# A graph layer with sorted slot gathers: aligned rows, coefficients picked with the node, empty rows skipped, second-half stores issued at once

## The chip, the cores and the metric

The kernel runs on one core of one Trainium2 chip. The metric is the device time of the whole program in microseconds (us); lower is better.

## The reference

`x` is 2048 x 128, `adj` is 2048 x 2048 (below called A), W is 128 x 128, a is 1 x 256, all float32.

```python
h  = max(layernorm(x), 0)
XW = h @ W
s_col = XW @ a[0, :128];  s_row = XW @ a[0, 128:]
den = exp(leaky_relu(s_row[:, None] + s_col[None, :], 0.01))
num = A @ den
att = where(num != 0, den / num, 0)
out = x + A @ (att @ XW)
```

Each entry of `den` is one of two products of a row factor and a column factor, by the sign of the sum. So the kernel sorts the columns by score and lays the rows of A-transposed out by where a row changes sign; the product A @ den then becomes a product with rows gathered in that order.

## The kernel before, in words

P is 128, N is 2048, T = 16 tiles of 128 nodes, H = 1024 columns of A-transposed in one half.

**Front.** SyncE loads the 16 row tiles of A into a ring of four SBUF slots (`ring`). TensorE transposes each (`turn_adj`), ScalarE copies the result into `big` (`copy_turned`). Beside it the layer norm, XW, the scores, and a sort of the column scores by counting (VectorE compares, TensorE counts). TensorE then makes, of small matmuls, the sorted weights and the place of each node.

**Scratch in memory.** `adj_t0` and `adj_t1` are DRAM tensors for the two halves of A-transposed. Each has one zero row at index 0, 2048 node rows from index 1, and 32 carry rows (sums over nodes for each block). A row has HX = H + 2 = 1026 floats, 4104 bytes: the last two floats are the node's coefficients gp and -p. `store_piece(h, k)` on SyncE writes two tiles (1026 KB) of half h; eight pieces make a half. The first half's stores are issued when tile 7 of A is copied, the second half's when tile 15 is copied, and there piece k also waits until 2k slot steps have been multiplied.

**Slots.** A block is 128 sorted columns. A node belongs to one block. A slot step has 126 places for nodes of one block and two for its carry rows; there are S = 32 slot steps in a half, STEPS = 64 in all. In step g, `gather(g)` on GpSimd fetches 128 rows of `adj_t` into one of eight half slots of `ring` by the indices `slot_idx[:, s]`; `den(g)` on ScalarE makes the 128 x 128 factor `den_now` with the two coefficients that came with the gathered rows as scale and bias; `slots(g)` on TensorE multiplies the two (two matmuls of 512 columns, each recorded as two); `add(g)` on VectorE adds the result into `big`. An unused place has index 0 and fetches the zero row. Worked out from the inputs of the reference, the 16 blocks hold 1385, 290, 119, 86, 61, 44, 21, 14, 5, 6, 5, 5, 5, 2, 0 and 0 nodes, so that steps 0 to 12 of a half have all 128 places in use (one of them 127), step 13 has 38 nodes, steps 14 to 20 have 119, 86, 61, 44, 21, 14 and 5, the others 6 or fewer, and steps 28 to 31 none.

**Order around the change.** GpSimd issues gathers in order; `gather(g)` waits until step g-8 is multiplied, the first eight until their ring slot is transposed away (steps 6 and 7: tile 15). The first gather also waits for `slot_idx`, for all eight stores of the first half, and for the four stores of the first carry rows (`store_carries(0, ..)`). On TensorE tile 15 is transposed after step 2 (`H1_TURN`), and in steps 5 to 12 the second half's carries are summed (`carries`, L471). ScalarE stores them after step 14 and waits for their landing in step 15, ahead of `inverse(0)`. Block e of a half is finished (`scale` and `att` on VectorE, `inverse` on ScalarE) in the steps after its last slot, and `product(e)` on TensorE first comes after step 21. When all 64 steps are done, `final` multiplies with the stored rows of A-transposed, reloaded by SyncE, and writes the result.

Of the kernel before, what the change touches and what calls it, by code (L numbers as in the profile page):

```python
# [34 lines left out]
def build_gnn(nc, x, adj, w, a, out):  # L35
# [26 lines left out]
    DEN_LEAD = 3  # L62
# [6 lines left out]
    HX = H + 2  # L69
    ROWS = 1 + N + 2 * T  # L70
    FIRST_CARRY = 1 + N

    H1_TURN = {2: T - 1}
# [19 lines left out]
    with ExitStack() as ctx:  # L93
# [5 lines left out]

        adj_t = [nc.dram_tensor(f"adj_t{h}", (ROWS, HX), F32, kind="Internal").ap() for h in range(2)]  # L100
        adj_t_rows = [v[1:1 + N, :].rearrange("(t p) i -> p t i", p=P) for v in adj_t]
# [3 lines left out]

        big = sb("big", [P, T, 2 * HX])
        ring = sb("ring", [P, RING, 2 * HX])
# [5 lines left out]

        half_slots = [ring[:, k // 2, k % 2 * HX:(k % 2 + 1) * HX] for k in range(HALF_RING)]

        def half_of(h, t, first=0, n=H):
            return big[:, t, h * HX + first:h * HX + first + n]

        x_sb = reg_w[:, :].rearrange("p (t f) -> p t f", f=P)
        lo_hot = reg_w[:, :].rearrange("p (t r) -> p t r", r=P)  # L120
        pick_row = reg_sq[:, 0:T * P // 2].bitcast(BF16).rearrange("p (t r) -> p t r", r=P)
        pick_lo, pick_hi = [reg_sq[:, T * P // 2 + k * T * S // 2:T * P // 2 + (k + 1) * T * S // 2].bitcast(BF16).rearrange(
            "p (t s) -> p t s", s=S) for k in range(2)]
# [9 lines left out]
        def temp(*shape):  # L133
# [14 lines left out]
        w_aug = sb("w_aug", [P, FA])  # L148
# [3 lines left out]
        node = sb("node", [P, T])  # L152
        prow = sb("prow", [P, 1])
        prow_one = sb("prow_one", [P, 1])
        row_flag = sb("row_flag", [P, 4])
        carry_consts = sb("carry_consts", [2 * T, 2])
# [4 lines left out]
        gp_nat = sb("gp_nat", [P, T])  # L161
        w_nat = sb("w_nat", [P, T])
        w_sorted = sb("w_sorted", [P, T])
# [23 lines left out]
        in_step = den_now[:, 2:4, :].rearrange("p a b -> p (a b)").bitcast(BF16).rearrange("p (a b) -> p a b", b=S)  # L187

        before_short, ones_wide = [den_now[:, 0, k * P // 2:(k + 1) * P // 2].bitcast(BF16) for k in range(2)]
        no_row = den_now[0:6, 2:4, :].rearrange("p a b -> p (a b)")[:, 0:HX // 6]  # L190
# [3 lines left out]
        sort_in = reg_sq[:, 3 * N // 4:N].rearrange("p (t n) -> p t n", n=2 * T)  # L194
# [12 lines left out]
        names = """ld_x ld_w ld_a ident_zero consts tri_ok zeros_ok w_turned w_turned_sb wa_done wa_sb std_ok var_ok  # L207
            norm_ok h_turned h_sb xw_done xw_sb col_done row_done col_sb row_sb adj_turned adj_sb dve_step compared_ok
            later_counted max_ok top_spread shift_ok nat_ok exps_ok row_exp_ok values_ok w_clamped xw_stored xw_ok rank_ok lo_ok lo_square_ok
            lo_hot_ok sort_in_ok sorted_done sorted_ok node_sorted_ok w_inv_ok goes_on_ok bound_in_ok bound_done in_block_done place_done  # L210
            shorts_ok consts_ok consts_stored member_ok hit_ok weights_ok carry_done carry_sb_ok pick_ok pick_done slots_ok w_bc_done w_bc_ok den_ok num_done num_added
# [3 lines left out]
        (ld_x, ld_w, ld_a, ident_zero, consts, tri_ok, zeros_ok, w_turned, w_turned_sb, wa_done, wa_sb, std_ok, var_ok,  # L215
         norm_ok, h_turned, h_sb, xw_done, xw_sb, col_done, row_done, col_sb, row_sb, adj_turned, adj_sb, dve_step,
         compared_ok, later_counted, max_ok, top_spread, shift_ok, nat_ok, exps_ok, row_exp_ok, values_ok, w_clamped,
         xw_stored, xw_ok, rank_ok, lo_ok, lo_square_ok, lo_hot_ok, sort_in_ok, sorted_done, sorted_ok, node_sorted_ok, w_inv_ok, goes_on_ok, bound_in_ok,
         bound_done, in_block_done, place_done, shorts_ok, consts_ok, consts_stored, member_ok, hit_ok, weights_ok, carry_done, carry_sb_ok, pick_ok, pick_done, slots_ok, w_bc_done,
# [16 lines left out]
        def _(sp):  # L236
# [10 lines left out]
            def store_piece(h, k):  # L247
                t = k * PIECE_T
                sp.dma_start(adj_t_rows[h][:, t:t + PIECE_T, :],  # L249
                             big[:, t:t + PIECE_T, h * HX:(h + 1) * HX]).then_inc(adj_t_stored[h], 16)  # L250

            sp.wait_ge(adj_sb, T // 2 * C)
            sp.wait_ge(values_ok, 4)
# [6 lines left out]
            for k in range(PIECES):  # L260
                if k:

                    sp.wait_ge(num_done, 2 * k * HC)
                store_piece(1, k)

            def reload(h, t):
                sp.dma_start(half_of(h, t), adj_t[h][1 + t * P:1 + (t + 1) * P, 0:H]).then_inc(reloaded[h][t], 16)
# [21 lines left out]
        def _(pool):  # L289
# [8 lines left out]
            for t, base, step, mult in ((iota_row, 0, 1, 0), (iota_low, -P, 1, 0), (iota_step, 0, 1, 0),  # L298
                                        (iota_tile, 0, P, 0), (iota_one, 1, 1, 0), (node, 0, P, 1), (prow, 0, 0, 1),
                                        (prow_one, 1, 0, 1)):  # L300
# [8 lines left out]
            pool.wait_ge(w_clamped, 1)  # L309
            pool.wait_ge(hit_ok, 1)  # L310
            for k, v in enumerate((w_nat, node)):
                nc.gpsimd.tensor_tensor(sort_in[:, :, k * T:(k + 1) * T], wide[:, 0:T, :],
                                        v[:].unsqueeze(2).broadcast_to((P, T, T)), ALU.mult).then_inc(sort_in_ok, 1)
# [6 lines left out]
            def gather(g):  # L320
# [7 lines left out]
                if g == S:  # L328
# [4 lines left out]
                    in_offset=bass.IndirectOffsetOnAxis(ap=slot_idx[:, s:s + 1], axis=0)).then_inc(gathered[k], 16)  # L333
# [14 lines left out]
        def _(pe):  # L348
# [147 lines left out]
            for c in range(C):  # L496
                if c == 1:
                    pe.wait_ge(carry_sb_ok, 1)
                if c >= 2:
                    pe.wait_ge(w_bc_ok, c - 1)  # L500
# [506 lines left out]
```

## Time and profile before

| | |
|---|---|
| median of 3 runs | 390.33 us (389.86 to 391.07) |
| the profiled execution's own time | 389.18 us |
| its span | 387.4 us, so 1.8 us lie around the span |
| TensorE busy | 322.6 us, 83% |
| VectorE, ScalarE, GpSimd busy | 218.9, 190.2, 89.2 us |
| mean granted TensorE clock | 0.944 of full |
| moved by DMA | 89.85 MB |

The busy share of TensorE is a mean over stages: in some it never stops, in others it waits for rows. What an edit is worth is read in its own stage.

### The profile page before, as it was taken

The numbers are of one execution on the slowest core, as the hardware profiler recorded it, in microseconds if no ns is written. First come the engines' busy times: TensorE is split into PE (matmuls) and PEld (weight loads), VectorE is DVE, ScalarE is ACT, GpSimd is POOL, SyncE is SP. The second block draws the span as 40 slices with busy tenths as digits, with TensorE's granted clock in tenths as the row PEclk, the third lists the DMA queues.
The fourth block names the chain that finished last, engine by engine and source line by source line (L and its number), as shares of the span: only waits on it lengthen the run. The fifth ranks groups of instructions, "written<-read, shape, count | busy, mean of one in ns | idle before, by whom it ended". The sixth has DMA issues, their size and how long they took to land.

```text
span 387.4 us, 4565 instructions
## 1 busy us (share of the span) xinstructions
PE 322.6 (83%) x1435; PEld 164.8 (43%) x1435; DVE 218.9 (57%) x328; ACT 190.2 (49%) x291; POOL 89.2 (23%) x100
## 2 busy tenths in 40 slices
PE   7999879940494885549999999999989969998995
PEld 2797866840241322113444444443434334443442
DVE  3979689400051333436899999999999970001011
ACT  1628978110240112129998878849999960001100
POOL 2000001001536433433577443434100000000000
PEclk9999998885598999996999999999999989999998
DMA  7957999999749999993789988887584711113012
GB/s 265 415 196 269 376 386 259 239 214 227 280 172 307 293 315 322 346 335 138 253 291 329 304 298 298 296 281 266 180 311 134 245 55 54 56 54 108 0 51 57
DMA packets 26899, 89.85 MB, mean 232 GB/s; under 512 B 2670, under 2 KB 7164, under 8 KB 24828
## 3 DMA queue, kind: packets, MB, share of 16 engines
q1 hardware_dynamic: 16644, 54.63, 44.6%
q0 software_dynamic: 9728, 34.67, 27.1%
q10 hardware_dynamic: 504, 0.27, 0.3%
q8 instruction: 11, 0.18, 0.2%
q14 instruction: 12, 0.10, 0.1%
HBM read 70.39 MB, written 19.18 MB: 231 GB/s over the span
## 4 chain that ended last, share of the span: by engine, by line
PE 57%; DMA 25%; DVE 6%; ACT 4%; issue 3%; SPq 2%; ACTq 1%; POOL 0%; DVEq 0%; POOLq 0%
PE ps L520 22%; PE ps L551 15%; PE ps L531 13%; DMA ring<-adj_t,slot_idx 13%; DMA adj_t<-big 9%; PE ps L358 3%; SPq L249 2%; ACT big L610 2%; DMA adj_t<-reg_sq 2%; DMA reg_w<-in_x 2%; DVE big L928 1%; DVE reg_w L779 1%; PE ps L403 1%; PE ps L412 1%; PE ps L420 1%
## 5 line engine op out<-in xcount | busy, mean ns | idle before, releaser
L520 PE MATMUL ps<-ring,den_now 128*128 128x512 f32 x256 | 127.4, 629 | 46.1 <-ACT den_now L686 43.2
L928 DVE SCALAR_TENSOR_TENSOR big<-big,goes_on,ps 128x1024 f32 x64 | 81.8, 1278 | 77.8 <-PE ps L520 77.5
L520 PEld LDWEIGHTS ps<-ring,den_now 128*128 128x128 f32 x256 | 47.2, 198 | 118.1 <-issue 83.7
L331 POOL DMA_INDIRECT ring<-adj_t,slot_idx x64 | 65.0, 1015 | 128.3 <-PE ps L520 79.1
L686 ACT ACTIVATE den_now<-reg_w,ring 128x128 f32 x64 | 30.8, 485 | 73.7 <-DMA ring<-adj_t,slot_idx 50.6
L551 PE MATMUL ps<-big,row_bc 128*128 128x512 f32 x128 | 58.0, 608 | 5.0 <-issue 3.7
L531 PE MATMUL ps<-big,table 128*128 128x512 f32 x128 | 60.0, 592 | 0.0
L945 DVE TENSOR_TENSOR big<-reg_n,reg_sq 128x1024 f32<-128x1024 f32 x32 | 39.1, 1221 | 7.0 <-ACT reg_sq L704 7.0
L937 DVE SCALAR_TENSOR_TENSOR reg_n<-row_bc,w_inv,big 128x1024 f32<-128x1024 f32 x32 | 41.0, 1282 | 1.5
L700 ACT ACTIVATE reg_sq<-big 128x1024 f32<-128x1024 f32 x32 | 33.7, 1052 | 16.0 <-DVE big L945 10.8
L551 PEld LDWEIGHTS ps<-big,row_bc 128*128 128x128 f32 x128 | 24.5, 194 | 36.0 <-issue 34.4
L531 PEld LDWEIGHTS ps<-big,table 128*128 128x128 f32 x128 | 24.2, 189 | 30.8 <-issue 30.8
L702 ACT ACTIVATE reg_sq<-reg_sq,eps_col 128x1024 f32<-128x1024 f32 x32 | 36.8, 1149 | 1.0
L610 ACT COPY big<-ps 128x512 f32<-128x512 f32 x64 | 32.6, 612 | 9.0 <-PE ps L358 8.9
L704 ACT ACTIVATE reg_sq<-reg_sq 128x1024 f32<-128x1024 f32 x32 | 33.8, 1057 | 1.0
L358 PE MATMUL ps<-ident,ring 128*128 128x128 f32 x256 | 32.4, 280 | 1.9 <-ACT big L610 1.5
L358 PEld LDWEIGHTS ps<-ident,ring 128*128 128x128 f32 x256 | 29.0, 144 | 3.7 <-issue 2.7
L952 DVE TENSOR_TENSOR row_bc<-ps,p_nat 128x1024 f32<-128x1024 f32 x2 | 2.4, 1222 | 33.6 <-PE ps L540 33.6
L316 POOL DMA_INDIRECT table<-xw_dram,node_sorted x16 | 20.1, 1259 | 4.9 <-issue 4.9
L984 DVE TENSOR_TENSOR ring<-ps,ring 128x512 f32<-128x512 f32 x4 | 2.8, 692 | 28.0 <-PE ps L562 28.0
L710 ACT COPY ring<-ps 128x512 f32<-128x512 f32 x2 | 1.2, 586 | 33.0 <-PE ps L531 33.0
L471 PE MATMUL ps<-big,reg_n 128*32 128x256 f32 x256 | 16.3, 382 | 1.2 <-issue 1.2
(167 smaller groups left out, 187.1 us busy)
## 6 DMA issues: line engine op xcount, KB each, us to landing
adj_t<-big SPq DMA_DIRECT2D x16, 1026.0 KB, 18.7
ring<-in_adj SPq DMA_DIRECT2D x16, 1024.0 KB, 6.9
big<-adj_t SPq DMA_DIRECT2D x32, 512.0 KB, 5.6
xw_dram<-table SPq DMA_DIRECT2D x1, 1024.0 KB, 31.2
ring<-adj_t,slot_idx POOLq DMA_INDIRECT x64, 6.7
out<-ring SPq DMA_DIRECT2D x4, 256.0 KB, 2.3
table<-xw_dram,node_sorted POOLq DMA_INDIRECT x16, 13.3
adj_t<-den_now ACTq DMA_DIRECT2D x4, 32.0 KB, 9.9
```

The lines of the kernel that those rows point to most:

```text
L331: nc.gpsimd.indirect_dma_start(out=half_slots[k], out_offset=None, in_=adj_t[h], in_offset=bass.IndirectOffsetOnAxis(ap=slot_idx[:, s:s + ...
L358: last = nc.tensor.transpose(ps[:, C + g, k * P:(k + 1) * P], ring[:, r % RING, t * P:(t + 1) * P], ident[:])
L520: nc.tensor.matmul(ps[:, b + c, :], den_now[:, k, :], half_slots[k][:, c * CH:(c + 1) * CH], start=True, stop=True).then_inc(num_done, 1)
L531: nc.tensor.matmul(ps[:, C + h * HC + c, :], table[:, J, 0:FO], half_of(h, J, c * CH, CH), start=(J == 0), stop=(J == T - 1), skip_group_c ...
L551: last = nc.tensor.matmul(ps[:, c, :], att_sum[:, t, :], half_of(c // HC, t, c % HC * CH, CH), start=(t == 0), stop=(t == T - 1))
L610: nc.scalar.copy(big[:, g * G:(g + 1) * G, first:first + P], ps[:, C + g, :].rearrange("p (k i) -> p k i", k=G)).then_inc(adj_sb, 1)
L700: nc.scalar.activation(sq, half_of(h, J), ACT.Square).then_inc(squared, 1)
L702: nc.scalar.activation(sq, sq, ACT.Ln, bias=eps_col[:, 1:2]).then_inc(logged, 1)
L704: nc.scalar.activation(sq, sq, ACT.Exp, scale=-1.0).then_inc(recip_ok, 1)
L928: V.scalar_tensor_tensor(out=part, in0=part, scalar=goes_on[:, s:s + 1], in1=ps[:, b:b + HC, :].rearrange("p b n -> p (b n)"), op0=ALU.mul ...
L937: V.scalar_tensor_tensor(out=scaled[e % 2], in0=row_bc[:, h * H:(h + 1) * H], scalar=w_inv[:, J:J + 1], in1=half_of(h, J), op0=ALU.max, op ...
L945: V.tensor_tensor(half_of(h, J), scaled[e % 2], squares[e % 2], ALU.mult).then_inc(att_ok, 1)
```

## The change

- Rows are 1024 floats, 4096 bytes, and start at multiples of 4096 bytes: the coefficients and the zero row are gone from `adj_t`, and with them four small stores at the start and four small copies on ScalarE.
- The coefficients of each slot come from the matmul that picks the node (`pick_step` has three parts: the node, gp and p), into `slot_gp` and `slot_np` in SBUF. `den(g)` takes them from there and does not wait for the gather. ScalarE runs five steps ahead (DEN_LEAD) and not three.
- An unused place gets an index beyond the tensor; the gather is given a bound and leaves such rows out. The half slot keeps what it held, with a coefficient of zero.
- `store_piece(1, k)` does not wait for slot steps.
- Tile 15 is transposed after step 0 and not after step 2; tile 13 ahead of the block bounds; the last two quarters of the sorted weights are spread in steps 1 and 2; the sort runs in three bf16 parts, and the sorted node numbers are made apart.

```diff
     HALF_RING = 2 * RING
-    DEN_LEAD = 3
+    DEN_LEAD = 5
...
-    HX = H + 2
-    ROWS = 1 + N + 2 * T
-    FIRST_CARRY = 1 + N
-
-    H1_TURN = {2: T - 1}
+    SKIP = 4 * N
+    WSORT = 3
+
+    H1_TURN = {0: T - 1}
+    W_BC_AT = {1: 2, 2: 3}
...
-        adj_t = [nc.dram_tensor(f"adj_t{h}", (ROWS, HX), F32, kind="Internal").ap() for h in range(2)]
+        adj_t = [nc.dram_tensor(f"adj_t{h}", (N + 2 * T, H), F32, kind="Internal").ap() for h in range(2)]
...
             sp.wait_ge(adj_sb, T * C)
             for k in range(PIECES):
-                if k:
-
-                    sp.wait_ge(num_done, 2 * k * HC)
                 store_piece(1, k)
...
             pool.wait_ge(w_clamped, 1)
+            nc.gpsimd.tensor_copy(w_split[:, 0, :], w_nat[:]).then_inc(w_part_ok, 1)
...
                 nc.gpsimd.indirect_dma_start(
                     out=half_slots[k], out_offset=None, in_=adj_t[h],
-                    in_offset=bass.IndirectOffsetOnAxis(ap=slot_idx[:, s:s + 1], axis=0)).then_inc(gathered[k], 16)
+                    in_offset=bass.IndirectOffsetOnAxis(ap=slot_idx[:, s:s + 1], axis=0),
+                    bounds_check=N + 2 * T - 1, oob_is_err=False).then_inc(gathered[k], 16)
...
             pe.wait_ge(pick_ok, 4)
             for t in range(T):
-                for k, v in enumerate((pick_lo, pick_hi)):
-                    last = nc.tensor.matmul(ps[:, 3, 0:S], pick_row[:, t, :], v[:, t, :],
-                                            start=(t == 0 and k == 0), stop=(t == T - 1 and k == 1))
+                last = nc.tensor.matmul(ps[:, 3, 0:3 * S], pick_row[:, t, :], pick_step[:, t, :],
+                                        start=(t == 0), stop=(t == T - 1))
...
-            for r in range(4, T - 3):
+            for r in range(4, T - 2):
                 copy_turned(r)
                 if r == EXPS_AFTER:
                     exponentials()
-                if r == ROW_EXP_AFTER:
-                    row_exponentials()
...
-                act.wait_ge(gathered[k], 16 * (g // HALF_RING + 1))
+                if g == G:
+                    act.wait_ge(w_bc_ok, 2)
+                if g == 2 * G:
+                    act.wait_ge(w_bc_ok, 3)
+                if g == 3 * G:
+                    act.wait_ge(w_bc_ok, 4)
                 J = nc.scalar.value_load(block_int[0:1, s:s + 1], min_val=0, max_val=T - 1)
                 nc.scalar.activation(den_now[:, k, :], w_bc[:, bass.ds(J * P, P)], ACT.Relu,
-                                     bias=half_slots[k][:, H + 1:HX], scale=half_slots[k][:, H:H + 1]).then_inc(den_ok, 1)
+                                     bias=slot_np[:, s:s + 1], scale=slot_gp[:, s:s + 1]).then_inc(den_ok, 1)
...
+            for f, v in enumerate((node_skip[:], gp_nat[:], p_nat[:])):
+                V.tensor_tensor(pick_step[:, :, f * S:(f + 1) * S], in_step, by_tile(v, S),
+                                ALU.mult).then_inc(pick_ok, 1)
...
-            V.tensor_tensor(slot_idx[:], block_of[:], ps[:, 3, 0:S], ALU.add).then_inc(slots_ok, 1)
+            V.tensor_tensor(slot_idx[:], block_of[:], ps[:, 3, 0:S], ALU.subtract).then_inc(slots_ok, 1)
```

Where it moves instructions, two places matter. The first is TensorE from the sums of the first carries (L471 before, L486 after) to the first slot steps (L520 and L541; two rows' matmuls are one step). L358 and L373 are the transposes of a tile of A. Before:

```order
61 L471 MATMUL ps<-big,reg_n 32x256 x64
62 L485 MATMUL ps<-reg_sq,reg_w 128x32 x16
63 L491 MATMUL ps<-reg_sq 128x32 x32
64 L502 MATMUL ps<-ident,w_sorted 128x128 x16
65 L358 MATMUL ps<-ident,ring 128x128 x16
66 L520 MATMUL ps<-ring,den_now 128x512 x6
67 L358 MATMUL ps<-ident,ring 128x128 x16
68 L520 MATMUL ps<-ring,den_now 128x512 x6
69 L471 MATMUL ps<-big,reg_n 32x256 x8
```

In the changed kernel the same stretch reads so (L511 spreads the sorted weights, L522 makes the sorted nodes):

```order
61 L486 MATMUL ps<-big,reg_n 32x256 x64
62 L500 MATMUL ps<-reg_sq,reg_w 128x48 x16
63 L505 MATMUL ps<-reg_sq,ring 128x96 x16
64 L511 MATMUL ps<-ident,w_sorted 128x128 x4
65 L522 MATMUL ps<-reg_w 128x16 x32
66 L511 MATMUL ps<-ident,w_sorted 128x128 x4
67 L373 MATMUL ps<-ident,ring 128x128 x16
68 L541 MATMUL ps<-ring,den_now 128x512 x2
69 L373 MATMUL ps<-ident,ring 128x128 x16
70 L541 MATMUL ps<-ring,den_now 128x512 x2
71 L511 MATMUL ps<-ident,w_sorted 128x128 x4
72 L541 MATMUL ps<-ring,den_now 128x512 x2
```

The transposes of tile 15 stand behind one step where they stood behind three, and half of the weight spreading stands among the steps. The second place is ScalarE at the first carries and the first factors. Before (L664 and L667 copy and store the carries, L685 and L686 are `den`):

```order
27 L610 COPY big<-ps 128x4x128 x4
28 L664 COPY den_now<-ps 128x256
29 L667 DMA adj_t<-den_now 32x256 x4
30 L672 COPY w_sorted<-ps 128x16
31 L675 COPY reg_w<-ps 128x512 x4
32 L685 TENSOR_LOAD block_int
33 L685 ISA x2
34 L686 ISA
35 L686 ACTIVATE den_now<-reg_w,ring 128x128
```

In the changed kernel the carries are stored at the same place, after the row exponentials (L659), and the factor no longer reads `ring`:

```order
19 L659 ACTIVATE row_bc<-row_bc,shift 128x2048
20 L678 COPY den_now<-ps 128x256
21 L681 DMA adj_t<-den_now 32x256 x4
22 L687 COPY reg_w<-ps 128x512
23 L702 TENSOR_LOAD block_int
24 L702 ISA x2
25 L703 ISA
26 L703 ACTIVATE den_now<-reg_w,slot_np,slot_gp 128x128
```

What moved: one of four weight copies stands ahead of the first factor, and the factor's operands come from small SBUF tiles.

## Rows read from the trace of the kernel before

**Rows 1.** Each engine's busy time in stretches of the span, clock, DMA share, GB/s.
```profile
36.00:54.00 18.00, 15.83 (x231) 15.38 (x229) 14.05 (x45) 17.53 (x40) 0.36 (x1) 1.00 0.99 382
76.00:90.00 14.00, 5.94 (x44) 5.70 (x43) 0.00 (x0) 2.34 (x4) 0.00 (x0) 0.74 1.10 209
124.00:164.00 40.00, 29.10 (x156) 10.27 (x154) 13.92 (x11) 5.81 (x13) 15.72 (x17) 0.98 1.05 319
181.80:262.00 80.20, 80.13 (x183) 33.59 (x184) 73.26 (x62) 65.04 (x90) 42.47 (x37) 1.00 0.85 292
262.00:309.00 47.00, 44.73 (x107) 18.36 (x105) 45.75 (x40) 45.15 (x51) 5.64 (x6) 1.00 0.66 227
309.00:387.40 78.40, 68.98 (x173) 30.96 (x172) 12.44 (x13) 10.92 (x13) 0.00 (x0) 0.96 0.19 57
```

**Rows 2.** The chain that ended last, by time: start, duration, what.
```profile
59.96 34.94 DMA adj_t<-big
...
95.88 4.63 DMA ring<-adj_t,slot_idx
...
102.22 7.05 PE ps L520 x12
109.27 1.75 PE ps L358 x16
...
137.00 27.02 DMA ring<-adj_t,slot_idx
...
166.81 6.34 DMA adj_t<-reg_sq
173.23 0.28 ACTq L685
...
181.79 1.96 PE ps L520 x4
```

**Rows 3.** Who waited for whom on TensorE, 95.9 to 181.8: total, times, longest.
```profile
PE ps L520 <- ACT den_now L686: 43.2, 14, 20.3
PE ps L520 <- DVE big L928: 0.6, 1, 0.6
```

**Rows 4.** DMA queues and issues, 60 to 92: packets, MB, share; median us to landing.
```profile
q1 hardware_dynamic: 1960, 7.14, 108.3%
...
adj_t<-den_now ACTq DMA_DIRECT2D x4, 32.0 KB, 9.9
```

**Rows 5.** GB/s in 40 slices of the stretch 90 to 97.
```profile
GB/s 352 446 375 387 270 211 120 132 185 167 111 138 97 32 149 182 158 185 205 222 269 345 348 328 348 345 348 339 328 290 275 231 249 228 214 187 141 79 41 47
```

**Rows 6.** DMA queues, 124 to 164; q0 holds the gathers, q1 the stores.
```profile
q0 software_dynamic: 1896, 6.62, 54.7%
q1 hardware_dynamic: 1579, 6.09, 49.9%
```

**Rows 7.** Instructions by time: start, duration, engine, what, idle before.
```profile
111.29 0.94 POOL L331 DMA_INDIRECT ring<-adj_t,slot_idx  x1 [8.01 <-PE ps L358]
...
122.89 3.43 PE L520 MATMUL ps<-ring,den_now 128*128 128x512 f32 x4 [5.54 <-ACT den_now L686]
...
147.02 1.98 PE L520 MATMUL ps<-ring,den_now 128*128 128x512 f32 x4 [1.44 <-ACT den_now L686]
...
165.51 1.74 ACTq L667 DMA_DIRECT2D adj_t<-reg_sq  x4
```

**Rows 8.** The gathers: count, ns min/median/max, first and last start.
```profile
L331 POOL DMA_INDIRECT ring<-adj_t,slot_idx x64: 932/937/1605, 95.9 to 276.8; - x64
```

**Rows 9.** The small work of the front: chain pieces, then instructions by time.
```profile
38.59 0.22 ACT big L637
38.81 0.12 ACT big L638
...
65.94 2.35 DVE L895 TENSOR_TENSOR reg_sq<-reg_n,den_now 128x1024 bf16<-128x1024 f32 x2
...
70.38 3.76 PE L485 MATMUL ps<-reg_sq,reg_w 128*128 128x32 f32 x32
...
73.97 0.98 PE L491 MATMUL ps<-reg_sq 128*128 128x32 bf16 x32
...
75.06 0.19 DVE L914 TENSOR_TENSOR slot_idx<-block_of,ps 128x32 uint32<-128x32 f32 x1 [2.65 <-PE ps L491]
```

More of the change, by code:

```diff
@@ L112, in build_gnn @@
         table = sb("table", [P, T, FA])
-        half_slots = [ring[:, k // 2, k % 2 * HX:(k % 2 + 1) * HX] for k in range(HALF_RING)]
+        half_slots = [ring[:, k // 2, k % 2 * H:(k % 2 + 1) * H] for k in range(HALF_RING)]
         def half_of(h, t, first=0, n=H):
-            return big[:, t, h * HX + first:h * HX + first + n]
+            return big[:, t, h * H + first:h * H + first + n]
         x_sb = reg_w[:, :].rearrange("p (t f) -> p t f", f=P)
[L120 to L123, printed above, removed]
+        lo_square = reg_w[:, 0:N // 2].bitcast(BF16).rearrange("p (t r) -> p t r", r=P)
+        node_in = reg_w[:, CH:CH + T * T].bitcast(BF16).rearrange("p (k t n) -> p k t n", t=T, n=T)
+        lo_hot = reg_w[:, N // 2:N].bitcast(BF16).rearrange("p (t r) -> p t r", r=P)
+        pick_step = reg_sq[:, 0:3 * T * S].rearrange("p (t n) -> p t n", n=3 * S)
+        pick_row = ring[:, 0, :].rearrange("p (t r) -> p t r", r=P)
         w_bc = reg_w
@@ L505, in _ @@
                 last.then_inc(w_bc_done, 1)
+            pe.wait_ge(sorted_ok, 1)
+            spread_w(0, 2)
+            pe.wait_ge(node_in_ok, 2)
+            pe.wait_ge(slots_ok, 3)
+            for t in range(T):
+                for k in range(2):
+                    last = nc.tensor.matmul(ps[:, 3, 0:T], lo_hot[:, t, :], node_in[:, k, t, :],
+                                            start=(t == 0 and k == 0), stop=(t == T - 1 and k == 1))
+            last.then_inc(node_done, 1)
+            pe.wait_ge(carry_sb_ok, 1)
+            spread_w(1, 0)
             turn_adj(T - 2)
@@ L635, in exponentials @@
                 act.wait_ge(exps_ok, 3)
-                for h in range(2):
-                    nc.scalar.copy(big[:, :, h * HX + H], gp_nat[:]).then_inc(values_ok, 1)
-                    nc.scalar.mul(big[:, :, h * HX + H + 1], p_nat[:], -1.0).then_inc(values_ok, 1)
+                nc.scalar.mul(neg_gp[:], gp_nat[:], -1.0).then_inc(exps_ok, 1)
             def row_exponentials():
@@ L710, in copy_sums @@
                     nc.scalar.copy(sum_t[h][:, c * CH:(c + 1) * CH], ps[:, C + h * HC + c, :]).then_inc(sum_t_part, 1)
-            act.wait_ge(slots_ok, 1)
-            act.wait_ge(w_bc_ok, C)
+            act.wait_ge(slots_ok, 3)
+            copy_w(0, 2)
+            act.wait_ge(w_bc_ok, 1)
+            for g in range(G):
+                den(g)
+            copy_w(1, 0)
+            copy_turned(T - 2)
+            for g in range(G, DEN_LEAD):
+                den(g)
             act.wait_ge(sorted_ok, 1)
-            for g in range(DEN_LEAD):
-                den(g)
-            copy_turned(T - 2)
             e = 0
@@ L888, in _ @@
             loose(V.scalar_tensor_tensor(out=place, in0=node_step, scalar=-float(R), in1=place, op0=ALU.mult, op1=ALU.add))
[L889 removed]
             link(V.tensor_tensor(in_step, by_tile(node_step, S), by_block(iota_step[:], T), ALU.is_equal))
[L891 to L898 removed]
+            for f, v in enumerate((node_skip[:], gp_nat[:], p_nat[:])):
+                V.tensor_tensor(pick_step[:, :, f * S:(f + 1) * S], in_step, by_tile(v, S),
+                                ALU.mult).then_inc(pick_ok, 1)
+            dve.wait_ge(adj_turned, (T - 3) * C)
+            V.tensor_tensor(pick_row, by_tile(place, P), by_block(iota_row, T), ALU.is_equal).then_inc(pick_ok, 1)
+            dve.wait_ge(sorted_done, 1)
+            V.tensor_reduce(w_sorted[:], ps[:, 1, 0:WSORT * T].rearrange("p (k n) -> p n k", n=T), AX_X,
+                            ALU.add).then_inc(sorted_ok, 1)
+            dve.wait_ge(sort_in_ok, WSORT)
+            dve.wait_ge(node_in_ok, 2)
             link(V.tensor_tensor(wide[:, :, 0:T - 1], by_block(last_step[:, 0:T - 1], S), by_tile(iota_step[:], T - 1),
```

162 lines of the change are left out of this document (85 added, 77 removed).

## The prediction

> **What bounds the kernel now.** The stretches of the span show three regimes [rows 1]. From 181.8 to 262 TensorE is busy 80.13 of 80.20 us; from 262 to 309 TensorE (44.7) and VectorE (45.8 of 47 us) share the bound; from 309 to the end the last products fill 69 of 78 us. Nothing in these 205.6 us waits for a gather, a store or a factor. So the question lies ahead of 181.8 us, and there TensorE is idle much of the time: 14.0 us at 76 to 90 hold 5.9 of its work, 40 us at 124 to 164 hold 29.1.
>
> The chain shows why [rows 2]. One piece of 34.94 us is the last store of the first half: it lands at 94.9, and the first gather starts at 95.88. Then the chain is gathers, one piece 27.02 us long, and at 166.81 the stores of the second carries (6.34), which ScalarE waits for ahead of the first `inverse`. The table of waits for 95.9 to 181.8 has 43.2 us of TensorE waiting for the factor of L686 [rows 3]; but that factor itself waits for the gather, so the gather is what counts. In 124 to 164 the 16 DMA engines are full (share 1.05, 319 GB/s) [rows 1], about half of it gathers and half stores of the second half [rows 6]. The stretch is bound by DMA, and TensorE is at full clock there (0.98).
>
> Which steps is that? Counting L520 rows, step 0 starts at 102.22, step 6 at 122.89, step 12 at 147.02, step 21 at 181.79 [rows 2, 7]. Steps 6 to 12 take 24.1 / 6 = 4.0 us each. The work of one is 1.98 us [rows 7].
>
> **The change part by part**, in order of time, against the profiled execution's own 389.2 us (1.1 under the median).
>
> *Front.* The value copies leave ScalarE's chain (0.55 us) for one of about 0.1 [rows 9]. I cost it at nothing: the loads of A behind it run at 382 GB/s with DMA share 0.99 [rows 1] and set when the stores begin. The new small work: the sort has one bf16 pass (before 3.76 us [rows 9]), the pick grows from 0.98 us of bf16 to float32 with 96 columns. The nearest row is the float32 sort, 3.76. `pick_row` is float32 (before 2.35 us [rows 9]); two more parts of some 0.7 each. VectorE now waits for the sort before its step table. Together the indices come 0 to 3 us after the 75.06 of before [rows 9], and weights and factors by about 82. All of it lies under the stores until 94.9; were that cover gone, it would set a floor near 83.
>
> *Aligned rows, first half.* In 60 to 92 q1 moves 7.14 MB in 32 us, 223 GB/s [rows 4]. The half is 8.4 MB, 37.7 us at that pace, from about 57.3 to 95.0. What aligned stores cost, no row shows directly. Bounds: 223 GB/s (no gain) and the 382 GB/s of the aligned loads [rows 1], which gives 22.0 us. The nearest row is `xw_dram`, an aligned store of 512-byte rows that comes right behind: 328 to 348 GB/s for eight slices, then less [rows 5]. I take 300 GB/s: 28.0 us, landing at 85.3, first gather at 86.2 in place of 95.9: **-9.7 us**. At the loads' pace another gate holds: the carry rows, issued to 72.2, take 9.9 us to land [rows 4], first gather about 83 (-12.9). With no gain 0.
>
> The Trainium skill (DMA: Bandwidth & Descriptors, "How a descriptor splits into AXI transactions") says that a descriptor is cut into 256-byte transactions and that one not starting at a multiple of 256 fetches and pays for the bytes below it. By that rule alone a 4104-byte row costs a few per cent more than 4096, the first gather would be 1 to 2 us earlier, and the total about 370. The row shows 223 against 382 GB/s, a gap that such a rule does not fill.
>
> *Steps 0 to 6.* Before, gather 0 lands at 100.51 and TensorE starts at 102.22 [rows 2], since the factor comes between: 1.6 us saved. Gather 6 starts at 111.29, 15.4 us after gather 0, as it needs tile 15 transposed, which stands behind step 2. Now: landing +4.7, a first step of 3.4 (half clock, as at 122.89 [rows 7]), transposes 1.75 [rows 2], issue: +10.5. So everything from step 6 on comes **-4.9 us** relative to gather 0 (the 1.6 included). The stores of the second half begin earlier by as much. ScalarE's copies and the two weight spreads lie in TensorE's wait for gather 6, over 5 us [rows 7].
>
> *Stores at once.* Issuing them together costs and gains nothing by itself: in 124 to 164 q1 is never short of stores though held back [rows 6]. DMA does the same work; gathers and stores go on sharing. Steps 7 to 12 still have 128 rows each, so skipping gives nothing there. I keep the pace of 4.0, and for aligned rows take **-2 us** (0 if they bring nothing; 6 steps at 4.0 falling to 3.3 would be -4).
>
> *Skipped rows.* From step 12 to step 21 the kernel before takes 34.8 us (147.02 to 181.79) [rows 2, 7]. Steps 13 to 21 now have 40, 121, 88, 63, 46, 23, 16, 7 and 8 rows, 412 in place of 1152. At the pace of before (4.0 / 128 = 0.031 us a row) that is 12.9 us; TensorE needs 9 x 1.98 = 17.8. What is late next is the chain of the second carries: they are summed right after step 12 (+3), copied 0.35, issued 1.74 [rows 7], landed 6.3 (up to 9.9) [rows 2, 4], and from there to step 21 it was 181.79 - 173.23 = 8.6 (`inverse`, `att`, `add`). Sum 20.0 to 23.6; I take 21.0: **-13.8 us**.
>
> *After step 21.* 205.6 us, unchanged: the second half's gathers had time already. GpSimd must issue two gathers and one small gather in three issues of some 0.94 plus gaps of 0.3 [rows 8], 3.7 us, for each two steps and one product of 5.3.
>
> Sum: -9.7 - 4.9 - 2 - 13.8 = -30.4; 389.2 - 30.4 = 358.8, say **359 us**.
>
> **The rivals.**
> - *Alignment brings nothing.* 223 GB/s is what writes of this size get. For it: the stretch 76 to 90 holds 209 GB/s at a full DMA share. Against: `xw_dram`'s slices at 345. Then -4.9 - 13.8: **370 to 372**.
> - *Rows beyond the bound are not cheaper,* or the later steps wait for something else. The gathers keep their pace until the stores end. Then -9.7 - 4.9 - 2: **372 to 373**.
> - *The bounded gather is dear on GpSimd.* No row shows one. A plain one takes 0.94 us, and the gaps are 0.3. The last gather starts at 276.8 [rows 8], 180.9 after the first; the steps end at 309. With d more for each, the last starts at 86.2 + 64 x (1.24 + d) + 16 x 1.25 = 185.6 + 64d, and the steps end some 7 us later. That is later than 309 from d = 1.8 us, and with d = 2.5 about 44 us: **about 430, slower**. Against it: the rest of the instruction is unchanged.
> - *Rows at a pitch of 4096 bytes strike the same part of the memory together.* If stores fell to half the present pace, 37.7 us would be 75, on either half: first gather at 133, total about **410 or more**; it turns to slower once the first stores take some 18 us longer. Against: A itself has rows at 8192-byte pitch and loads at 382 GB/s. The Trainium skill (DMA: Bandwidth & Descriptors, "Latency and other measured facts") reports such a fall for row pitches from 2 MiB on; no run here shows one.
>
> **How the numbers follow.** About 0.3% (1.2 us) is what a measurement of this kernel can tell from no change. Forecast 0.64 (its own range 351 to 366); alignment brings nothing 0.20; rows not cheaper 0.08; dear gather 0.03; memory pitch 0.03; several gains lost together so that nothing is left 0.02. The lower end 350 takes the gate at 83 (-3.2 more) and steps faster by 4 to 5; the upper 375 takes in both rivals near 372 and leaves out the slower ones. Faster 0.92, same 0.02, slower 0.06.
>
> **What the changed profile would show.** The last store of the first half lands at 82 to 88 and not 95; q1 moves near 300 GB/s there. The software queue has about 4,200 row packets of 4096 bytes in place of 8,192. Step 0 starts 5 us after gather 0; step 12 comes 44 to 47 after gather 0; step 21 follows step 12 by about 21 us; from step 21 to the end 205 to 206. A landing near 95 means the first rival; 30 us or more from step 12 to 21 the second; GpSimd starts over 3 us apart the third. The likeliest way to be wrong is the pace of stores, which no row gives, then how gathers share with eight stores queued.

## The result and the profile after

The changed kernel takes 349.57 us (median of 4 runs, 349.34 to 350.44), the kernel before 390.41 (389.86 to 391.07): a ratio of 0.8957, 95% interval 0.8936 to 0.8979, about 40.8 us faster. The forecast was 359 us with a range of 350 to 375: the direction held, the size missed, and the median lies 0.4 us below the range. The profiled execution took 349.77 us for a span of 347.8; before it was 389.18 and 387.4. Each ratio below is to the kernel before, run beside it, and compares fast runs alone, while medians and ranges take in every run, slow ones too (one of p4352, five of p4104, one of wide_noskip).

The chain that ended last, changed kernel, in the order of time (start, duration, what; L541 is the slot product, L373 the transposes, L486 the carries). It answers [rows 2].

```profile
59.54 19.77 DMA adj_t<-big
...
80.34 4.57 DMA ring<-adj_t,slot_idx
85.05 3.75 PE ps L541 x4
88.80 2.47 PE ps L373 x16
...
105.72 1.91 PE ps L541 x4
107.64 1.00 PE ps L486 x16
108.64 1.93 PE ps L541 x4
...
111.32 18.38 DMA ring<-adj_t,slot_idx
...
141.21 1.96 PE ps L541 x4
```

The last store of the first half lands at 79.3 and not at 94.9, and the first gather goes out at 80.34, not 95.88. Between 91 and 110 us the chain is TensorE's own work: steps, weight spreads and carries follow each other without a gap, where the kernel before had gathers of up to 27 us in it. One long gather is left: it lands 18.38 us after its issue, beside the queued stores, and TensorE waits 0.93 us for it, at 129.8.

The stretches of the span (columns as in [rows 1]: PE, PEld, DVE, ACT, POOL busy, clock, DMA share, GB/s):

```profile
60.00:76.00 16.00, 15.55 (x240) 11.77 (x237) 13.88 (x36) 7.70 (x14) 2.69 (x3) 0.91 1.03 416
...
104.00:122.00 18.00, 18.00 (x122) 6.57 (x120) 7.68 (x6) 5.40 (x12) 10.40 (x11) 1.00 1.03 416
141.70:222.00 80.30, 80.21 (x184) 33.67 (x183) 73.42 (x62) 64.74 (x88) 43.51 (x37) 1.00 0.64 211
...
268.50:347.80 79.30, 69.94 (x172) 31.62 (x172) 12.27 (x12) 10.76 (x13) 0.00 (x0) 0.95 0.18 59
```

The DMA engines are as full as before (share 1.03) but move 416 GB/s (409 of them the big stores' queue, q1, in 62 to 76) in place of q1's 223 [rows 4] while only stores run, and 416 in place of 319 while stores and gathers share them [rows 1]. At that pace TensorE is busy 18.00 of 18.00 us through steps 6 to 12. The last two rows are the old ones again: from step 21 on nothing changed but the gathers' bytes.

The queues in 104 to 122 us, to be read against [rows 6]:

```profile
q1 hardware_dynamic: 1068, 4.11, 56.0%
q0 software_dynamic: 1065, 3.34, 46.0%
```

All eight stores of the second half are queued here, and the gathers still get their half: 1065 packets against 1068. The packets are not of one size, though. Over the whole span the gathers' queue has as many packets as before and half the bytes (before, then changed):

```profile
q0 software_dynamic: 9728, 34.67, 27.1%
```

```profile
q0 software_dynamic: 9728, 18.37, 15.7%
```

Each of the 3968 rows beyond the bound leaves a packet of 4 bytes, 7 to 9 ns long, where 4224 rows of 4096 bytes are fetched at some 160 ns each. Such a packet takes a turn as a row does: in 116 to 122 us q0 has 388 packets, 153 of them of 4 bytes, and q1 389. So while stores are queued, a row left out saves its own time but still lets a row of the stores pass.

TensorE's waits in 80 to 141.7 (total, times, longest), for [rows 3]:

```profile
PE ps L541 <- DMA ring<-adj_t,slot_idx: 7.3, 2, 6.4
PE ps L541 <- DVE big L960: 2.1, 2, 1.6
```

43.2 us of waiting have become 9.4, and 6.4 of these lie ahead of step 0.

### The profile page after: what moved, and what is told of

Same layout as the page of the kernel before. It is cut to its first block, busy times and chain, and to the rows that moved or that the text cites. A ratio compares the mean times of both kernels' runs of the same rounds, so it can differ in the third digit from the quotient of the medians.

```text
span 347.8 us, 4605 instructions
## 1 busy us (share of the span) xinstructions
PE 317.9 (91%) x1451; PEld 164.4 (47%) x1451; DVE 220.8 (63%) x328; ACT 189.9 (55%) x287; POOL 97.1 (28%) x107
## 4 chain that ended last, share of the span: by engine, by line
PE 69%; DMA 14%; DVE 7%; issue 3%; ACT 3%; SPq 2%; DVEq 0%; POOLq 0%; ACTq 0%
PE ps L541 28%; PE ps L574 17%; PE ps L554 14%; DMA ring<-adj_t,slot_idx 7%; DMA adj_t<-big 6%; PE ps L373 4%; SPq L254 2%; DVE big L960 2%; ACT big L629 2%; DMA reg_w<-in_x 2%; DVE reg_w L809 1%; PE ps L418 1%; PE ps L427 1%; PE ps L435 1%; DVE row_bc L798 1%
## 5 line engine op out<-in xcount | busy, mean ns | idle before, releaser
L541 PE MATMUL ps<-ring,den_now 128*128 128x512 f32 x256 | 122.6, 610 | 11.9 <-DMA ring<-adj_t,slot_idx 7.3
L346 POOL DMA_INDIRECT ring<-adj_t,slot_idx x64 | 70.9, 1108 | 76.4 <-PE ps L541 50.3
L541 PEld LDWEIGHTS ps<-ring,den_now 128*128 128x128 f32 x256 | 45.7, 192 | 78.3 <-issue 75.1
L574 PE MATMUL ps<-big,row_bc 128*128 128x512 f32 x128 | 59.1, 618 | 5.0 <-issue 3.7
L703 ACT ACTIVATE den_now<-reg_w,slot_np,slot_gp 128x128 f32 x64 | 30.6, 485 | 25.7 <-PE ps L541 14.3
L373 PE MATMUL ps<-ident,ring 128*128 128x128 f32 x256 | 32.8, 282 | 1.8 <-ACT big L629 1.2
L373 PEld LDWEIGHTS ps<-ident,ring 128*128 128x128 f32 x256 | 29.8, 146 | 4.3 <-issue 3.2
L331 POOL DMA_INDIRECT table<-xw_dram,node_sorted x16 | 18.5, 1156 | 4.9 <-issue 2.4
L727 ACT COPY ring<-ps 128x512 f32<-128x512 f32 x2 | 1.2, 585 | 34.1 <-PE ps L554 34.1
L764 ACT COPY ring<-ps 128x512 f32<-128x512 f32 x4 | 2.3, 585 | 28.9 <-PE ps L574 28.9
```

The source lines that it names most:

```text
L346: nc.gpsimd.indirect_dma_start(out=half_slots[k], out_offset=None, in_=adj_t[h], in_offset=bass.IndirectOffsetOnAxis(ap=slot_idx[:, s:s + ...
L373: last = nc.tensor.transpose(ps[:, C + g, k * P:(k + 1) * P], ring[:, r % RING, t * P:(t + 1) * P], ident[:])
L541: nc.tensor.matmul(ps[:, b + c, :], den_now[:, k, :], half_slots[k][:, c * CH:(c + 1) * CH], start=True, stop=True).then_inc(num_done, 1)
L574: last = nc.tensor.matmul(ps[:, c, :], att_sum[:, t, :], half_of(c // HC, t, c % HC * CH, CH), start=(t == 0), stop=(t == T - 1))
```

## The experiments

In each profile I read five times: the first gather (G0), step 6, step 12, step 21 and the end of the span. The steps are counted in the rows of the slot product, as in the prediction. All in us:

| kernel | G0 | G0 to 6 | 6 to 12 | 12 to 21 | 21 to end | span |
|---|---|---|---|---|---|---|
| before | 95.9 | 27.0 | 24.1 | 34.8 | 205.6 | 387.4 |
| changed | 80.3 | 22.4 | 17.5 | 21.0 | 206.6 | 347.8 |
| before4128p: before, aligned | 82.6 | 22.2 | 20.2 | 29.3 | 206.0 | 360.4 |
| noskip: changed, all rows fetched | 80.9 | 21.6 | 17.5 | 21.6 | 205.5 | 347.0 |
| wide4104: changed, unaligned | 98.6 | 24.5 | 23.4 | 27.1 | 206.3 | 379.9 |
| wide_noskip: both | 97.8 | 26.5 | 24.5 | 31.5 | 206.3 | 386.6 |

Between before and changed the five differences are -15.5, -4.6, -6.6, -13.8 and +1.0, -39.6 in all (of the unrounded times).

### What is it about the row? Four pitches

**p4352.** Rows stay 4096 bytes long; only their distance in memory changes. The gather reads a flat view, with indices multiplied; the padding is zeroed at the start by four small DMAs.

```diff
-        adj_t = [nc.dram_tensor(f"adj_t{h}", (N + 2 * T, H), F32, kind="Internal").ap() for h in range(2)]
+        adj_t = [nc.dram_tensor(f"adj_t{h}", (N + 2 * T, 1088), F32, kind="Internal").ap() for h in range(2)]
+        adj_t_flat = [v.rearrange("n (i k) -> (n i) k", k=1) for v in adj_t]
...
-            V.tensor_tensor(slot_idx[:], block_of[:], ps[:, 3, 0:S], ALU.subtract).then_inc(slots_ok, 1)
+            link(V.tensor_tensor(block_of[:], block_of[:], ps[:, 3, 0:S], ALU.subtract))
+            V.tensor_scalar(slot_idx[:], block_of[:], float(1088), None, ALU.mult).then_inc(slots_ok, 1)
```

> The changed kernel with rows of 4096 bytes stored at a pitch of 4352 bytes (17 x 256) in place of 4096; indices multiplied by the pitch, the padding zeroed at the start by four small DMAs. Theory A (only where a row starts and ends against small units of memory counts): the stores of the first half stay at 160 ns a row, land 79 to 81 us plus at most 2 us for the zeroing, total 349 to 353. Theory B (a power-of-two pitch is what is fast or slow): the pace of stores changes, total 5 us or more away from 349.6. This is also the control for the other pitches.

Measured: 352.23 us (350.58 to 361.85), ratio 0.8958 (0.8911 to 0.9004); first gather at 82.69, some 2 us late, which I put down to the zeroing. The ratio is that of the changed kernel, 0.8957: a power-of-two pitch neither helps nor hurts here, and theory B is out.

**p4104.** The same with 1026 for 1088.

> As the run with a pitch of 4352 bytes, but with the pitch of before, 4104 bytes; rows are still 4096 bytes long and unused places are still skipped. Theory A (alignment makes the stores fast): the first half's last store lands near 95, the first gather near 96 (+15), steps 6 to 12 take 3.5 to 4.0 us each (+4 to +6), total 368 to 372. Theory C (the length of 4104 bytes, two floats beyond 4096, or the empty rows' shared address made the DMA slow): total as with 4352, 349 to 353.

Measured: 397.75 us (391.83 to 400.23), ratio 1.0084 (1.0024 to 1.0144): nothing is left of the gain, and this is more than either theory said. The issues of 0 to 40 us of this run tell why (KB each, median us to landing):

```profile
ring<-in_adj SPq DMA_DIRECT2D x4, 1024.0 KB, 24.5
row_bc<-in_L_gnn_W SPq DMA_DIRECT2D x1, 64.0 KB, 35.3
adj_t<-den_now ACTq DMA_DIRECT2D x2, 16.0 KB, 27.5
```

The third row is my zeroing of the padding, 2048 pieces of 8 bytes for each half: it took 27.5 us to land and held up the loads beside it, so that W landed after 35.3 us (7.5 in p4128). The front was spoiled by these small stores, which are no part of what was to be tested, and the first gather came at 121.16. They had landed long before the half's own stores, which are in the chain as

```profile
88.47 31.64 DMA adj_t<-big
```

against 19.77 us in the changed kernel. These rows are 4096 bytes long, so theory C's length of 4104 bytes is not needed for the slow pace. Steps 6 to 12 took 21.4 us, between the changed kernel's 17.5 and the 24.1 of before. wide4104, below, repeats the pitch without the small stores.

**p4128** and **p4160.** The same with 1032 and 1040 floats.

> Pitch 4128 bytes: every row starts at a multiple of 32 bytes, every second one not at a multiple of 64. If the unit is 32 bytes, as with 4352 (349 to 353). If it is 64 bytes, half of the rows are slow: first gather 84 to 92, total 355 to 363. If it is 256 bytes, as slow as 4104.

> Pitch 4160 bytes: every row starts at a multiple of 64 bytes, three of four not at a multiple of 256. If the unit is 64 bytes or less: as with 4352, total 349 to 353. If rows must start at multiples of 256: three of four rows slow, first gather near 90 or later, total 360 or more.

Measured: 354.14 us (352.42 to 356.54), ratio 0.9034 (0.8975 to 0.9093), and 354.90 us (351.87 to 357.11), ratio 0.9071 (0.9023 to 0.9120). The 62 to 76 us stretch, when only stores run, q1 of p4352, p4128 and wide4104 (packets, MB, share), one fence each:

```profile
q1 hardware_dynamic: 1489, 5.77, 101.1%
```

```profile
q1 hardware_dynamic: 1461, 5.64, 102.4%
```

```profile
q1 hardware_dynamic: 759, 2.94, 110.5%
```

In the same 14 us the third moves half. Rows that all start at multiples of 32 bytes are stored at 399 (p4160) to 412 GB/s, whether or not they meet multiples of 64 or 256; rows at a pitch of 4104, of which one in four starts at a multiple of 32, at 210. A pitch that gives multiples of 16 was not tried.

The rule that the prediction took from the Trainium skill (DMA: Bandwidth & Descriptors, "How a descriptor splits into AXI transactions") would make rows off multiples of 256 a few per cent dearer. The rows agree in size, 403 and 399 GB/s against 412, and it is a small effect beside the halving. As a whole p4160 is about 1% slower than p4352, clear of the intervals, and p4128 lies between them; that is more than the stores' pace accounts for, and its cause stays open.

The slow pace is not even over the rows. Of the row packets of q1 in 62 to 76 us, wide4104 has 716, of which 376 take under 180 ns, as 1372 of 1400 do in the changed kernel; a tenth of them take 783 ns or more. So it is not that each row off a multiple of 32 costs one and the same amount more.

### Alignment undone and alignment alone

**wide4104.** The changed kernel with 1026 floats in a row again, in SBUF too, the last two zero.

```diff
     HALF_RING = 2 * RING
+    HX = H + 2
...
-        big = sb("big", [P, T, N])
-        ring = sb("ring", [P, RING, N])
+        big = sb("big", [P, T, 2 * HX])
+        ring = sb("ring", [P, RING, 2 * HX])
```

> The changed kernel with rows of 1026 floats again (4104 bytes at a pitch of 4104, from tiles as wide in SBUF), the two extra floats zero and unused; zeroed in SBUF, so that no small stores disturb the start. Everything else as changed. Theory A (rows that do not start and end at multiples of 32 bytes cost the stores their pace): first gather at 93 to 97 (15 later than the changed kernel's 80.3), steps 6 to 12 in 23 to 25 us and not 17.5, total 368 to 374, near the forecast's own rival of 370 to 372. Rival (the slow stores of the run with a pitch of 4104 came from its zeroing stores at the start): 350 to 352.

Measured: 383.75 us (381.98 to 386.95), ratio 0.9825 (0.9758 to 0.9893): 34 us of the 41 go with the alignment. That is 10 to 16 us more than theory A and the prediction's own rival said. The chain's two pieces:

```profile
61.04 36.52 DMA adj_t<-big
98.63 4.61 DMA ring<-adj_t,slot_idx
```

And TensorE's rows from step 11 on show steps that wait, for the factor, or as "issue", which is a wait for nothing that the profile names:

```profile
143.64 1.96 PE L544 MATMUL ps<-ring,den_now 128*128 128x512 f32 x4 [1.54 <-issue]
146.53 1.98 PE L544 MATMUL ps<-ring,den_now 128*128 128x512 f32 x4
150.39 1.96 PE L544 MATMUL ps<-ring,den_now 128*128 128x512 f32 x4 [0.88 <-issue]
153.69 1.96 PE L544 MATMUL ps<-ring,den_now 128*128 128x512 f32 x4 [1.34 <-ACT den_now L709]
159.27 8.78 PE L544 MATMUL ps<-ring,den_now 128*128 128x512 f32 x16 [3.63 <-issue]
```

**before4128.** The other way round: the kernel before, rows of 4104 bytes at a pitch of 4128.

```diff
-        adj_t = [nc.dram_tensor(f"adj_t{h}", (ROWS, HX), F32, kind="Internal").ap() for h in range(2)]
+        adj_t = [nc.dram_tensor(f"adj_t{h}", (ROWS, HX + 6), F32, kind="Internal").ap() for h in range(2)]
```

> The kernel before with only its row pitch changed, 4128 bytes for 4104: rows of 4104 bytes now start at multiples of 32 bytes but still end 8 bytes into one. If starts alone count: first gather near 83 and the total 350 to 362. If partial ends count as much: half or more of the slow pace stays, first gather 88 to 96, total 375 to 391.

Measured: 370.47 us (369.61 to 371.54), ratio 0.9452 (0.9406 to 0.9497). Inconclusive as to size: the chain at the start has the issue of a zeroing DMA in it, which held ScalarE.

```profile
7.80 12.07 ACTq L605
```

**before4128p.** The same with the zeroing issued from GpSimd.

```diff
-                act.dma_start(adj_t[h][1:1 + N, H:HX + 6].rearrange("(t p) i -> p t i", p=P),
+                nc.gpsimd.dma_start(adj_t[h][1:1 + N, H:HX + 6].rearrange("(t p) i -> p t i", p=P),
```

> before4128 once more, with the zeroing of the padding issued from GpSimd, so that it does not hold ScalarE's queue at the start (its first gather was 11 us late for that). Theory A (the start of a row is what counts, and alignment alone gives most of the gain): first gather at 81 to 84, steps 6 to 12 in 17.5 to 21 us, total 357 to 363. Rival (the other edits are needed for alignment to pay): 368 or more.

Measured: 361.19 us (359.49 to 362.10), ratio 0.9195 (0.9162 to 0.9228). All three parts of theory A hold (first gather 82.60, steps 6 to 12 20.2 us). A pitch of 4128 in place of 4104, and nothing else of the change, gives 31 us. Its q1 in 62 to 76 us:

```profile
q1 hardware_dynamic: 1412, 5.47, 100.4%
```

That is 391 GB/s with rows that still end 8 bytes into a 32-byte piece: such an end by itself costs a few per cent at most. The gathers gain nothing of their own from the pitch: in 200 to 260 us a gathered row takes 198 ns in the mean, and 193 in the kernel before.

Two readings are left for why the pitch of 4104 is slow, and no run here separates them. A start off a multiple of 32 bytes may be what is dear. Or it may be dear that two rows are written into one 32-byte piece, as at 4104 most rows of wide4104 start in the piece in which the row before ends, and none do at 4128. Rows of 4096 bytes at a pitch of 4136 would tell: three starts in four are off multiples of 32, and no piece is shared.

### Skipping the empty rows

**noskip.** The changed kernel; unused places fetch row 0, their coefficients stay zero.

```diff
-    SKIP = 4 * N
+    SKIP = 0
```

> The changed kernel with unused places fetching row 0 again (their coefficient stays zero), so that all gathers move 128 rows. My reckoning gave skipping 13.8 us, by the stretch from step 12 to step 21. Theory S (skipping does it): step 12 to 21 takes 30 us or more, total 359 to 364. Rival (with aligned rows the DMA engines keep up with 128 rows in each step, 256 rows of 160 ns over 16 engines being 2.6 us, and the chain of the second carries sets that stretch anyway): step 12 to 21 takes 21 to 24 us, total 349.5 to 353.

Measured: 350.02 us (349.48 to 352.39), ratio 0.8953 (0.8895 to 0.9011), where the changed kernel has 0.8957. The stretch from step 12 to 21 is 21.6 us against 21.0, so the rival holds. 16 MB fewer gathered bytes are worth nothing that can be measured.

**wide_noskip.** The same edit on wide4104.

> Rows of 4104 bytes at a pitch of 4104 as in wide4104, and unused places fetch row 0: both of the edits on the gathered rows undone. If skipping is worth what I reckoned where the DMA engines are the bound: step 12 to 21 takes 32 us or more in place of wide4104's 27.1, total 388 to 393, against 383.8 with skipping. If skipping is worth nothing with slow rows either: 383 to 385.

Measured: 388.35 us (385.19 to 393.62), ratio 0.9921 (0.9880 to 0.9963), against 0.9825 for wide4104: the intervals overlap a little (to 0.9893, from 0.9880), and the profiles differ by 6.7 us, 4.4 of it from step 12 to 21 (31.5 and 27.1). Skipping is probably worth something where the DMA engines are the bound, about a third of what I gave it.

### The order of work

**turn2.** Tile 15 transposed after step 2 again.

```diff
-    DEN_LEAD = 5
+    DEN_LEAD = 4
...
-    H1_TURN = {0: T - 1}
-    W_BC_AT = {1: 2, 2: 3}
+    H1_TURN = {2: T - 1}
+    W_BC_AT = {3: 2, 4: 3}
```

> The changed kernel with tile 15 transposed after step 2 as before, not after step 0, the weight spreads two steps later, and ScalarE four steps ahead. My reckoning gave the order 3.3 us (gather 6 and the stores earlier by that). If the wait for gather 6 stays the gate it was: step 6 starts 3 to 5 us later after the first gather than the 22.4 us of the changed kernel, total 352.5 to 354.5. If TensorE's own work fills the time: within 1 us of 349.6.

Measured: 351.21 us (349.45 to 353.84), ratio 0.8963 (0.8885 to 0.9040). The total can't be told from the changed kernel's. In the profile, gather 6 goes out 3.1 us later (95.11 for 92.04) but step 6 starts 23.8 us after G0 and not 22.4: 1.4 us. The rest lies under TensorE's work.

**gated.** The factor waits for its gather again.

```diff
-    DEN_LEAD = 5
+    DEN_LEAD = 4
...
+                act.wait_ge(gathered[k], 16 * (g // HALF_RING + 1))
                 J = nc.scalar.value_load(block_int[0:1, s:s + 1], min_val=0, max_val=T - 1)
```

> The changed kernel with the factor waiting for its gather again, and ScalarE four steps ahead. If that only costs the latency of the factor ahead of step 0: +1 to +2 us, 350.5 to 352. If ScalarE, held by one late gather, delays the steps after it too: +4 us or more.

Measured: 362.76 us (360.38 to 363.41), ratio 0.9249 (0.9183 to 0.9315), 11 to 13 us slower. Its table of waits on TensorE, 80 to 145 us:

```profile
PE ps L541 <- ACT reg_w L687: 13.6, 1, 13.6
PE ps L541 <- ACT den_now L704: 2.1, 4, 0.9
```

and ScalarE's rows around it:

```profile
92.24 0.49 ACT L704 ACTIVATE den_now<-reg_w,slot_np,slot_gp 128x128 f32 x1 [1.20 <-DMA ring<-adj_t,slot_idx]
92.64 0.56 ACT L687 COPY reg_w<-ps 128x512 f32<-128x512 f32 x1
93.11 2.05 ACT L629 COPY big<-ps 128x512 f32<-128x512 f32 x4
```

Not the latency of the factor, but what is queued behind it: the second weight copy stands behind four factors, each now held by a gather, and step 0 waits for that copy (to 93.26, with gather 0 landed near 86). The second expectation had the size, 4 us or more, but not this copy. Step 0 alone is 8.2 us later than in the changed kernel, and step 12 to 21 takes 23.8 us for 21.0. ScalarE's lead of four steps is in this run too; turn2, which has it as well, is at 351.21, so the wait is the main part. With ScalarE's work in this order, the factors must not wait for the gathers.

**held.** The stores of the second half one for every two steps again.

```diff
             for k in range(PIECES):
+                if k:
+
+                    sp.wait_ge(num_done, 2 * k * HC)
                 store_piece(1, k)
```

> The changed kernel with the second half's stores issued one for every two slot steps again. I forecast that this edit is worth nothing by itself, since the stores were never short of the queue. With aligned rows the queue drains faster: a store of 256 rows takes 2.6 us alone and 5.1 us beside gathers, two steps take 5.8. Theory nothing: 349 to 350.5, the second carries landing as before. Rival: the last store, issued after step 13, lands past the time when gather 32 needs it (after step 24), which costs 1 us or more; there are over 20 us between, so I expect none. A third case: fewer stores beside gathers 6 to 15 make the waits at steps 15 to 18 vanish, 0.5 to 1 us faster.

Measured: 347.85 us (347.63 to 348.14), ratio 0.8880 (0.8828 to 0.8933). Its runs all lie below those of the changed kernel (349.34 at least), and the intervals of the two ratios just don't meet (0.8933 and 0.8936), though the two kernels were not run side by side. It is the third case of the expectation: steps 13 to 18 run without a wait,

```profile
122.39 11.26 PE L544 MATMUL ps<-ring,den_now 128*128 128x512 f32 x24
134.20 3.73 PE L544 MATMUL ps<-ring,den_now 128*128 128x512 f32 x8 [0.54 <-DVE big L963]
```

where the changed kernel stops for gather 16 and again for an `add` behind `inverse(0)`:

```profile
123.14 5.72 PE L541 MATMUL ps<-ring,den_now 128*128 128x512 f32 x12
129.80 5.55 PE L541 MATMUL ps<-ring,den_now 128*128 128x512 f32 x12 [0.93 <-DMA ring<-adj_t,slot_idx]
```

So issuing the stores at once, the edit I called worth nothing, costs 1.7 us by the medians.

**late_wait.** ScalarE waits for the second carries two steps later.

```diff
-        carry_sb = [den_now[:, 6:8, :].rearrange("p a b -> p (a b)"), reg_sq[:, 0:Q]]
+        carry_sb = [den_now[:, 6:8, :].rearrange("p a b -> p (a b)"), reg_sq[:, H:H + Q]]
...
-                if g == T - 1:
+                if g == T + 1:
```

> The changed kernel with the second carries in another part of reg_sq, so that ScalarE waits for their landing ahead of the second inverse (step 17) and not of the first (step 15). If their landing sets step 12 to 21 (21.0 us, where TensorE's own work is 17.8): 2 to 3 us less there, total 346.5 to 348. If the summing chain behind it (add, inverse, att) sets it anyway: within 0.5 us of 349.6.

Measured: 349.13 us (348.89 to 349.77), ratio 0.8919 (0.8877 to 0.8962), not to be told from the changed kernel. In its profile step 12 to 21 is 20.1 us (119.87 to 140.01) in place of 21.0. The landing of the carries is not what sets the stretch to any size that matters, so that the chain by which I worked out 21.0 us met the measured 21.0 was a coincidence.

**best.** held and late_wait together.

> The changed kernel with the second half's stores held back as before and with the later wait for the second carries, both together. If both take their own stall away at steps 15 to 20: 346.5 to 347.8, faster than the changed kernel's 349.6. If the one covers the other: as held alone, 347.9 or more.

Measured: 347.90 us (347.40 to 348.94), ratio 0.8872 (0.8847 to 0.8897): as held alone, and its interval too lies below the changed kernel's. That bears out the gain of held, but not the account of where it comes from: in this profile step 12 to 21 takes 21.5 us, with short waits again, against held's 20.0, so the stretch differs by more than 1 us from one profile to the next. The version to keep is held: faster than the kernel before by 11%, and than the changed one by about 0.5%, a small difference.

## Why the prediction was wrong, by its own steps

- *What bounds the kernel*: right. The 205.6 us from step 21 on became 206.6, and all of the gain lies ahead.
- *Aligned rows, first half*: **the step that failed.** I gave 300 GB/s, 28.0 us for the half, "-9.7 us", from the xw store, and put the upper bound at the loads' 382 GB/s, 22.0 us. The DMA engines move 416 GB/s while aligned stores run, and the half took 22.9 us in all, from its first row packet at 56.4 to 79.3. G0 came 15.5 us earlier, beyond even the bound of -12.9, because the carry rows that were to hold it near 83 also land in 6.4 us and not 9.9 once the queue beside them is quick, the last at 78.7. The row I leaned on, slices at 345 GB/s, was of 512-byte rows; the loads of A were the nearer row.
- *Steps 0 to 6*: -4.9 forecast, -4.6 measured, but for another reason. turn2 gives the order of work 1.4 us; the kernel before with nothing but aligned rows (before4128p) has 22.2 us here, the whole gain.
- *The same stores and gathers in steps 6 to 12*: "-2 us (0 if they bring nothing ...)"; it was -6.6. The same mis-sizing: at 416 GB/s the stretch left the DMA engines' bound and became TensorE's, 2.92 us a step. The two mis-sized terms, 5.8 and 4.6 us, are the whole miss of 9 us and a little more; the other differences sum to +1.3.
- *Skipped rows*: -13.8 forecast, -13.8 measured, and wrong in cause. noskip has 21.6 us in place of 21.0. Aligning the rows of the kernel before alone brings 34.8 to 29.3; the other 7.7 us come between before4128p and noskip, whose difference is the set of other edits (the factor off the gather and further ahead, the order, stores at once, the row's length); skipping adds 0.6. I had priced the rows left out by the pace of a stretch that DMA bounds, and with aligned rows DMA no longer bounds it.
- *Stores at once*: forecast nothing, measured 1.7 us of loss. The share between queues was as I said (1065 to 1068), and in held's profile the wait for gather 16 is gone; that this is the whole of the loss is not shown.
- *The rivals*: "alignment brings nothing" was priced at 370 to 372; wide4104, which is that case, takes 383.8. I had counted the terms for order and skipping as if they stood by themselves, when they too need quick DMA. "Rows beyond the bound are not cheaper" is wrong as to the rows (7 to 9 ns against 160), but skipping them was worth next to nothing, without the loss that I gave it. The bounded gather takes 0.99 us for 0.94, a rise of 0.05 where 1.8 was the point of danger; in the group of gathers (count, ns min/median/max, first and last start), for [rows 8]:

```profile
L346 POOL DMA_INDIRECT ring<-adj_t,slot_idx x64: 984/989/1969, 80.3 to 236.7; - x64
```

The pitch of 4096 bytes did no harm. Of what I had asked the changed profile to show, the rows fetched (4224 for "about 4,200"), step 0 after G0 (4.7 us for 5) and step 12 to 21 (21.0) came as said, and step 21 to the end nearly (206.6 for 205 to 206). The landing of the stores (79.3 for 82 to 88), q1's pace (409 GB/s for 300) and step 12 after G0 (39.9 us for 44 to 47) did not, all three by the same quick stores.

Left open: which of the other edits makes the 7.7 us, why a pitch of 4104 bytes is slow, and what becomes of 16-byte alignment. For the first the traces point at the factor. TensorE's waits in before4128p, 125 to 155:

```profile
PE ps L526 <- ACT den_now L692: 7.6, 5, 3.6
```

The longest comes behind 4.4 us in which ScalarE waits for the second carries to land; five steps of lead, and no wait for the gather, can cover that. gated, which ties the factor back at a lead of four, has 23.8 us in this stretch, and so only 2.2 of the 7.7 us over noskip. No run has the lead of three back by itself.

## What to carry to other kernels

Look at the pitch of the rows that a kernel stores to memory, and so at where they start, not only at their length: two floats at the end of a row, with no padding behind them, halved the pace of the stores and cost 31 us of 390. When a stretch is bound by a resource whose price may change, do not add terms that were each worked out at the old price: the same quickening paid for three of mine, and the edit that removes traffic is worth nothing once the traffic is hidden. An edit that issues work earlier "for free" should be tried both ways after the one beside it has moved the bound.

## What the runs showed of the hardware that was not expected

- Stores of 4096-byte rows to memory run at 416 GB/s by one core, as quick as loads (382 in [rows 1]); those at pitches of 4128 and 4160 bytes, whose starts are multiples of 32, at 403 and 399 on their queue alone; at a pitch of 4104, where three starts in four are off multiples of 32, at 210 to 223.
- 2 x 2048 stores of 8 bytes, 32 KB in all, took 27.5 us to land and slowed everything beside them; 2 x 2048 stores of 32 bytes at multiples of 32 took 6.4 us (p4128; size and alignment both differ):

```profile
adj_t<-den_now ACTq DMA_DIRECT2D x2, 64.0 KB, 6.4
```

- A queue of up to eight stores and one of up to eight gathers share the DMA engines evenly by packets, whatever their size: 1068 to 1065 in the changed kernel, 1019 to 1019 in noskip (104 to 122 us). A gathered row beyond the bound still leaves a packet, of 4 bytes and 7 to 9 ns, and it takes its turn.
